# Gathered rows kept on chip between two stages, and a softmax laid over 80 partitions, in a four-layer graph network

**Profiler page.** The page is one execution under the profiler, slowest core; times in us unless marked ns, Lnnn a source line. Parts: engine busy times, 40 slices in busy tenths (PEclk is TensorE's granted clock), DMA queues, the critical chain, the costliest instruction groups (busy, mean ns, idle before and its releaser), DMA issues. The chain is left out here.

```text
span 2632.9 us, 40562 instructions
## 1 busy us (share of the span) xinstructions
PE 2122.5 (81%) x10406; PEld 1713.3 (65%) x10406; DVE 1660.8 (63%) x4694; ACT 1155.6 (44%) x2341; POOL 1339.7 (51%) x1008
## 2 busy tenths in 40 slices
PE   6789967549999998699999349946388777669998
PEld 4667745437777777588888248834366655558877
DVE  5747744457888886455555767735355555447777
ACT  1456645426556564311111114435366666554444
POOL 1456634377777773222221003368476666358886
PEclk9889987869999998799999669979699999889999
DMA  1044459878787782422222013369899999689998
GB/s 34 12 142 155 150 160 237 213 151 174 159 177 157 163 179 61 176 86 88 85 88 68 28 56 128 126 168 249 198 271 284 279 285 279 192 291 281 319 319 257
DMA packets 249600, 455.82 MB, mean 173 GB/s; under 512 B 41347, under 2 KB 43725, under 8 KB 249244
## 3 DMA queue, kind: packets, MB, share of 16 engines
q0 software_dynamic: 88240, 177.74, 35.0%
q1 hardware_dynamic: 161260, 276.95, 30.1%
HBM read 297.08 MB, written 157.49 MB: 173 GB/s over the span
## 5 line engine op out<-in xcount | busy, mean ns | idle before, releaser
L619 PE MATMUL e_ps<-e_m,e_same 128*128 128x256 f32 x320 | 100.5, 443 | 124.9 <-DVE e_carry L548 119.6
L699 POOL DMA_INDIRECT el_xs<-x,el_idx x40 | 40.8, 1021 | 289.9 <-DVE el_idx L785 286.7
L957 POOL TENSOR_TENSOR ea_biased<-ea_sums,ea_bias_row 128x512 f32<-128x512 f32 x40 | 52.1, 1303 | 250.4 <-ACT ea_sums L1037 250.4
L771 ACT ACTIVATE el_xT_hi<-el_psT 128x512 fp32r<-128x512 f32 x80 | 43.5, 595 | 308.3 <-PE el_psT L745 308.3
L1208 POOL DMA_INDIRECT nm_u<-x_sums,nm_idx x79 | 127.0, 1607 | 95.8 <-issue 55.1
L1196 POOL DMA_INDIRECT nm_x<-messages,nm_idx x79 | 130.3, 1649 | 85.6 <-DMA nm_x<-in_x_dram 68.9
L1461 POOL DMA_INDIRECT n_x<-attended,n_idx x79 | 122.3, 1548 | 99.5 <-issue 38.1
L619 PEld LDWEIGHTS e_ps<-e_m,e_same 128*128 128x128 f32 x320 | 63.5, 213 | 155.8 <-DVE e_carry L548 126.2
L1637 POOL DMA_INDIRECT n_v<-conv_sums,n_idx x79 | 123.6, 1564 | 49.5 <-DMA n_v<-conv_hidden 25.4
L624 PE MATMUL e_ps<-e_sums,e_carry 128*128 128x256 f32 x468 | 133.0, 410 | 15.7 <-ACT e_sums L587 15.7
L1467 POOL DMA_INDIRECT n_v<-x_sums,n_idx x79 | 122.3, 1549 | 44.3 <-issue 13.7
(11 more groups left out here) (328 smaller groups left out, 7022.7 us busy)
## 6 DMA issues: line engine op xcount, KB each, us to landing
n_x<-x SPq DMA_DIRECT2D x156, 256.0 KB, 9.4
x_sums<-e_sums SPq DMA_DIRECT2D x80, 256.0 KB, 4.4
nm_x<-in_x_dram SPq DMA_DIRECT2D x78, 256.0 KB, 4.5
x<-nm_y SPq DMA_DIRECT2D x78, 256.0 KB, 8.5
x<-n_x SPq DMA_DIRECT2D x78, 256.0 KB, 10.8
conv_hidden<-n_gz SPq DMA_DIRECT2D x78, 256.0 KB, 11.3
n_v<-conv_hidden SPq DMA_DIRECT2D x78, 256.0 KB, 7.7
out_dram<-n_y SPq DMA_DIRECT2D x78, 256.0 KB, 7.5
```

The source lines that it names most:

```text
L619: last[c] = nc.tensor.matmul(ps[c][s % B][:, 0:HALF], same[s][:, :], part[:, half[c]], start=n == 0, stop=alone and part is parts[-1])
```

**Timings so far.**

| | before |
|---|---|
| time, median of 3 (lowest to highest) | 2633.99 (2626.67 to 2655.96) |
| the profiled execution: time, and span of its trace | 2634.65, 2632.9 |
| TensorE matmul busy | 2122.5 (81%) |
| VectorE busy | 1660.8 (63%) |
| GpSimd busy | 1339.7 (51%) |
| ScalarE busy | 1155.6 (44%) |
| DMA queue q0 (issued by GpSimd): MB, share of the 16 engines | 177.74, 35.0% |
| DMA queue q1 (issued by SyncE): MB, share of the 16 engines | 276.95, 30.1% |

**Computes.**

```python
def _L0_gnn_ref(node_feats, edge_attrs, edge_feats, edge_index, ...):
    x0, x1 = _lin_irreps(x0, x1, W_up0, W_up1)        # 128 scalars, 128 x 3 vectors a node
    h = edge_feats
    for W in (W_mlp1, W_mlp2, W_mlp3):
        h = SILU_2MOM * silu(h @ W / sqrt(W.shape[0]))
    w1, w2, w3, w4 = split(h @ W_mlp4 / ..., 4)
    s0, s1 = x0[sender], x1[sender]
    p1 = w1 * s0 * y0;  p2 = (w2 * s0)[:, :, None] * y1[:, None, :]
    p3 = w3[:, :, None] * s1 * y0[:, None, :];  p4 = w4 * einsum('eum,em->eu', s1, y1) / SQRT3
    msg0 = segment_sum(concat(p1, p4), receiver);  msg1 = segment_sum(concat(p2, p3), receiver)
    return concat(_lin_irreps(msg0, msg1, W_out0, W_out1)) / AVG_NUM_NEIGHBORS

def _L1_gnn_ref(h, edge_index, W1, b1, W2, b2):
    x = h + segment_sum(h[send], rec)
    return relu(x @ W1 + b1) @ W2 + b2

def _L2_gnn_ref(x, edge_index, att_bias, ...):        # 8 heads of 64
    q, k, v = x @ Wq + bq, x @ Wk + bk, x @ Wv + bv
    logits = einsum('ehd,ehd->eh', q[rows] / 8, k[cols]) + att_bias
    p = exp(logits - segment_max(logits, rows)[rows])
    att = p / segment_sum(p, rows)[rows]
    return segment_sum(att[:, :, None] * v[cols], rows) @ Wo + bo

x = layernorm(x + L0(x, ...))      # x is 10000 x 512, float32; 5000 edges src -> dst
x = layernorm(x + L1(x, ...))
x = layernorm(x + L2(x, ...))
x = layernorm(x + L3(x, ...))      # two graph convolutions
```

**Change tried.**

- The 40 tiles of gathered rows get 80 KB on each partition (g.x_rows) and stay there until the first sums are done. The table x_edges, its 40 stores and its 40 loads are gone. In the sums the accumulating gather adds to these rows, and the layer norm is written over them.
- In edge_messages TensorE's program, and in the first sums the programs of GpSimd and TensorE, are unrolled over all 40 tiles. The other engines keep their loops. The lag from gather to sum is 6 tiles where it was 8.
- The logits stay as 128 x 4 x 8 x 10 and are turned at the start of edge_softmax to 80 rows (8 heads x 10 chunks) of 512. The scans run on these rows, twice for each direction: once to get what each chunk hands on, then again with what it receives. Between them the ends are turned onto one partition, scanned over the 80 rows, and turned back.
- Where neighbouring edges share a sender (joined, gap) is worked out in edge_logits, from keys loaded by 24 small DMAs. The output weight wo is loaded and split there too.

```diff
@@ -474,10 +475,10 @@
             same = [sb(f"same_parts{s}", [P, P], F32R) for s in range(S)]
             x_hi, x_lo = ([sb(f"{n}{s}", [P, D], F32R) for s in range(S)] for n in ("x_hi", "x_lo"))
         if normed:
-            lag = 8
...
@@ -504,12 +505,15 @@
                                              bounds_check=last_row, oob_is_err=False).then_inc(got_x[s], 16)
 
             def add_sums(i, s):
-                pool.wait_ge(comp_ready, i * S + s + 1)
-                hold(pool, got_x[s], i * 16 + 16, held)
-                nc.gpsimd.indirect_dma_start(x[s][:, :], None, comp, bass.IndirectOffsetOnAxis(comp_idx[:, s:s + 1], 0),
+                if in_order:
+                    hold(pool, comp_ready, i * S + s + 1, held)
+                else:
+                    pool.wait_ge(comp_ready, i * S + s + 1)
+                    hold(pool, got_x[s], i * 16 + 16, held)
+                nc.gpsimd.indirect_dma_start(g.x_rows[:, i * S + s, :] if in_order else x[s][:, :], None, comp, bass.IndirectOffsetOnAxis(comp_idx[:, s:s + 1], 0),
                                              bounds_check=last_sum, compute_op=ALU.add).then_inc(got_c[s], 16)
 
-            skewed(pool, ET, ([] if in_order else [(0, gather)]) + ([(2, add_sums)] if normed else []), S)
+            skewed(pool, ET, ([] if in_order else [(0, gather)]) + ([(lag - 6, add_sums)] if normed else []), S, peel=ET // S if in_order else 2)
 
...
@@ -528,8 +532,8 @@
 
             def measure(i, s):
                 t = i * S + s
-                dve.wait_ge(got_c[s], i * 16 + 16)
-                nc.vector.bn_stats(stats[:, s, :], x[s][:, :]).then_inc(measured, 1)
+                hold(dve, got_c[s], i * 16 + 16, held_dve)
+                nc.vector.bn_stats(stats[:, s, :], x_at(i, s)).then_inc(measured, 1)
 
...
@@ -573,10 +577,13 @@
 
             def apply(i, s):
                 t = i * S + s
-                act.wait_ge(coef_ready, t + 1)
-                if later(i):
-                    act.wait_ge(summed, t - S + 1)
-                nc.scalar.activation(m[s][:, :], x[s][:, :], ACT.Identity, bias=shift[:, s:s + 1],
+                if in_order:
+                    hold(act, coef_ready, t + 1, held_act)
+                else:
+                    act.wait_ge(coef_ready, t + 1)
+                    if later(i):
+                        act.wait_ge(summed, t - S + 1)
+                nc.scalar.activation(x_at(i, s) if in_order else m[s][:, :], x_at(i, s), ACT.Identity, bias=shift[:, s:s + 1],
                                      scale=(rdis if by_degree else rstd)[:, s:s + 1]).then_inc(m_ready, 1)
 
...
@@ -612,7 +619,7 @@
                 alone = isinstance(t, int) and t == 0
                 if not (isinstance(t, int) and t < B):
                     pe.wait_ge(emptied, t - B + 1)
-                parts = [m[s]] if normed else [x_hi[s], x_lo[s]]
+                parts = [g.x_rows[:, t, :]] if in_order else [m[s]] if normed else [x_hi[s], x_lo[s]]
                 last = [None, None]
                 for c in range(2):
                     for n, part in enumerate(parts):
@@ -625,7 +632,7 @@
                                                    start=False, stop=True)
                     last[c].then_inc(half_summed[c], 1)
 
-            skewed(pe, ET, [(lag, total)], S)
+            skewed(pe, ET, [(lag, total)], S, peel=ET // S if in_order else 2)
 
...
@@ -634,17 +641,11 @@
                 sp.wait_ge(emptied, t + 1)
                 sp.dma_start(out[bass.ds(t * P, P), :], sums[s][:, :]).then_inc(stored[s], 16)
 
-            def load(i, s):
-                t = i * S + s
-                if later(i):
-                    sp.wait_ge(m_ready, t - S + 1)
-                sp.dma_start(x[s][:, :], rows[bass.ds(t * P, P), :]).then_inc(got_x[s], 16)
-
             def load_weights(i, s):
                 if isinstance(i, int) and i * S + s == S - 1:
                     weights.load(sp)
 
-            skewed(sp, ET, ([(0, load)] if in_order else []) + [(0, load_weights), (lag, store)], S)
+            skewed(sp, ET, [(0, load_weights), (lag, store)], S)
             for s in range(S):
                 sp.wait_ge(stored[s], len(range(s, ET, S)) * 16)
...
@@ -663,17 +667,18 @@
         sem = lambda n: nc.alloc_semaphore(f"el_{n}")
         split = [split_weight(nc, ctx, n, w, KC, D) for n, w in zip(("wq", "wk", "wv"), weights)]
         w_parts = Weights(nc, ctx, split)
...
+            def joins():
+                dve.wait_ge(key_chunks, 3 * HEADS * 16)
+                nc.vector.tensor_tensor(g.joined[:, :], shared[:, 0:CHUNK + 1], shared[:, 1:CHUNK + 2], ALU.is_equal)\
+                  .then_inc(joins_ready, 1)
+                dve.wait_ge(joins_ready, 1)
+                nc.vector.tensor_scalar(g.gap[:, :], g.joined[:, :], 1.0, BIG, ALU.subtract, ALU.mult)
+                for b in range(2):
+                    nc.vector.tensor_reduce(g.whole[:, b:b + 1], g.joined[:, b:CHUNK + b], AX.X, ALU.min)
 
             def finish(i, s):
                 t, h = i * K + s, s % 2
...
@@ -812,13 +805,10 @@
                 dve.wait_ge(multiplied, t + 1)
                 if later(i):
                     dve.wait_ge(logit_ready, t - K + 1)
-                nc.vector.tensor_reduce(dots[:, s, :], prod[h][:, :].rearrange("p (h d) -> p h d", h=HEADS),
+                nc.vector.tensor_reduce(dots[:, s, :], q[h][:, :].rearrange("p (h d) -> p h d", h=HEADS),
                                         AX.X, ALU.add).then_inc(reduced, 1)
                 dve.wait_ge(reduced, t + 1)
-                if later(i):
-                    dve.wait_ge(logit_turned, t - K + 1)
-
-                nc.vector.scalar_tensor_tensor(logit[:, s, :], dots[:, s, :], float(DK) ** -0.5,
+                nc.vector.scalar_tensor_tensor(g.logits[:, s, :, bass.ds(i, 1)].rearrange("p h c -> p (h c)"), dots[:, s, :], float(DK) ** -0.5,
                                                g.rec[0][:, bass.ds(t, 1), 6:14].rearrange("p a b -> p (a b)"),
...
@@ -829,6 +819,10 @@
                     last = nc.vector.tensor_tensor(xT_lo[w][s % 2][:, :, :], psT[w][:, :, :],
                                                    xT_hi[w][s % 2][:, :, :].bitcast(F32), ALU.subtract)
                 last.then_inc(low, 1)
+                if isinstance(t, int) and t == K:
+                    w_next.lows(dve)
+                if isinstance(t, int) and t == K + 2:
+                    joins()
                 if not (isinstance(t, int) and t + K >= ET):
...
@@ -848,6 +842,15 @@
             sp.dma_start(g.key_dram[0].rearrange("(t p) -> t p", p=P), key_T[:, :]).then_inc(key_stored, 16)
             sp.wait_ge(key_stored, 16)
             sp.dma_start(g.key_row[:, 0, :], bias_rows(g.key_dram[0], EPAD)).then_inc(key_spread, 16)
+            sp.wait_ge(key_cleared, 1)
+            chunks = g.key_dram[0].rearrange("(c n) -> c n", n=CHUNK)
+            with nc.allow_non_contiguous_dma(reason="one key at each end of a chunk"):
+                for h in range(HEADS):
+                    sp.dma_start(shared[h * NCH:(h + 1) * NCH, 1:CHUNK + 1], chunks[:, :]).then_inc(key_chunks, 16)
+                    sp.dma_start(shared[h * NCH + 1:(h + 1) * NCH, 0:1], chunks[0:NCH - 1, CHUNK - 1:CHUNK]).then_inc(key_chunks, 16)
+                    sp.dma_start(shared[h * NCH:(h + 1) * NCH - 1, CHUNK + 1:CHUNK + 2], chunks[1:NCH, 0:1]).then_inc(key_chunks, 16)
+            sp.wait_ge(w_parts.low, 1)
+            w_next.load(sp)
 
...
-
-            nc.vector.memset(joined[:, 0:1], 0.0)
-            nc.vector.memset(joined[:, EPAD:EPAD + 1], 0.0)
-            link(nc.vector.tensor_tensor(joined[:, 1:EPAD], g.key_row[0:HEADS, 0, 1:EPAD],
-                                         g.key_row[0:HEADS, 0, 0:EPAD - 1], ALU.is_equal))
-            link(nc.vector.tensor_scalar(gap[:, :], joined[:, :], 1.0, BIG, ALU.subtract, ALU.mult))
-            link(nc.vector.tensor_tensor_scan(upto[:, :], gap[:, 0:EPAD], g.logits_T[:, :], -BIG, ALU.add, ALU.max))
-            link(nc.vector.tensor_tensor_scan(backwards(top), backwards(gap[:, 1:EPAD + 1]), backwards(upto),
-                                              -BIG, ALU.add, ALU.max))
-            nc.vector.tensor_tensor(p[:, :], g.logits_T[:, :], top[:, :], ALU.subtract).then_inc(centred, 1)
+            def both_ways(step, data, op0, op1, start, rows):
+                gate = g.gap if op0 == ALU.add else g.joined
+                nc.vector.tensor_tensor_scan(ahead[:, :], gate[:, 0:CHUNK], data, start, op0, op1)
+                nc.vector.tensor_tensor_scan(backwards(behind[:, :]), backwards(gate[:, 1:CHUNK + 1]), backwards(data),
+                                             start, op0, op1).then_inc(ends_ready, 1)
+                dve.wait_ge(ends_turned, step)
+                nc.vector.tensor_tensor_scan(before[:, 1:ROWS + 1], rows[:, 0, :], psE[:, 0, :], 0.0, op0, op1)
+                nc.vector.tensor_tensor_scan(backwards(after[:, 0:ROWS]), backwards(rows[:, 1, :]), backwards(psE[:, 1, :]),
```

(118 more changed lines are left out.)

66 lines of the change are left out of this document (28 added, 38 removed).

**Forecast.** Softmax was taken as bound by a VectorE chain, first sums by DMA, the message stage by TensorE. Savings of 50 + 42 + 3 + 6, about 101 us, gave 2533 us, between 2500 and 2567.

**After the run.** The edit saved 3.5% of the run time.

The changed kernel took 2548.49 us (median of 4 runs, 2544.51 to 2552.26), the kernel before 2640.15 us beside it (4 runs). The ratio is 0.9651, with a 95% interval of 0.959 to 0.9711: some 92 us less, between 76 and 108.

A forecast was written before the change was run, and what follows sets the result against it.

The forecast's parts named there:

- softmax 50: Softmax stage: one VectorE chain on 8 partitions, 75.4 us, becomes about 25 us on 80 partitions, 50 us saved.
- first sums 42: First sums: bound by DMA; dropping the loads takes 150 us to about 112, with a shorter start and lag 42 saved.
- message stage 3: Message stage: TensorE busy 209 of 213 us; removing stores gives nothing, unrolling at most 4 idle us; 3 us summed.
- logits 6: Logits stage: 40 small TensorE transposes go, about 6 us saved; new work hides in VectorE's slack.
- The forecast's rule: Softmax scans: time follows row length, so 10.81 us becomes 1.1 us on 80 partitions; eight scans take 9 us.
- the other steps: Softmax besides the scans: exchanges of chunk ends, transposes, exponential, reciprocal and product, together some 16 us.
- its reason: Message stage: TensorE is the bound, 209 of 213 us, so taking the stores away gives nothing.
- a shorter start: First sums: the start is shorter by a load and two tiles of lag; included in the 42 us, not sized separately.
- Bound by DMA, so scale by DMA work: First sums: DMA engines 92% busy; removed loads are about a quarter of the work, so 150 us become about 112.
- The other side named in the forecast: Whole kernel: no gain, 2640 us; chance 0.04 for within 1%, 0.01 for slower by over 1%.
- The first half: First sums: the accumulating gathers alone keep the DMA engines full; part of the 2640 us case, no separate chance.
- The second half: Message stage and first sums: loading longer unrolled programs holds up GpSimd and TensorE, eating the softmax's gain; 2640 us case.

**Why the prediction was right, and where one term was not.**

The forecast was 2533 us within 2500 to 2567, from a sum of about 101 us: softmax 50, first sums 42, message stage 3, logits 6. The kernel took 2548.49, and the traces, which are 87.6 us apart, give 54, 28.6, 0.9 and 4.3.

- **The main cause of the gain is the softmax on 80 partitions.** It was one chain on VectorE with rows of 5120 elements on 8 partitions: four scans of 10.81 us, two other passes of 5.48, one of 2.82. With rows of 512 a scan takes 1.2 us, and twice as many of them, two exchanges of chunk ends of about 1.6 us each, and the transposes still make a stage of 21.6 us instead of 75.4. With the old logits and softmax put back into the changed kernel it took 2610.88 us instead of 2548.49, and its trace lost 53.8 us in the softmax and 4.3 in the logits. Of the 54 us, 10.6 come from work moved to the logits stage and not from the shorter rows: a comparison of 5.48 us, the pass of 2.82 and 2.28 for weights. This is added up from the durations in the traces; no run moved that work alone. The forecast's rule, time by the length of a row and not by the number of elements, held; only the other steps, forecast at 16 us, were nearer 12. The Trainium skill, page "VectorE: DVE Perf Modes", section "Why `tensor_reduce` can't reduce along partition axis", says that each partition's lane is a pipeline of its own along the free dimension; the trace agrees, with 10.81 us for a scan of 40960 elements on 8 partitions and 1.22 us for as many on 80. The Trainium skill, page "DVE: opcode table, instruction layouts, handler registers and perf-mode slots", section "Datapath and trigger behaviour", says that the built-in scan runs at half throughput; the trace agrees, with 10.81 us for a scan and 5.48 for a subtraction of the same 8 x 5120 elements.
- **The message stage gave 0.9 us where 3 were put in the sum**, so next to nothing, as its reason said. TensorE was 209 of 213 us busy there before and after, while the DMA share fell from 0.47 to 0.31. From its first carry to its last it took 189.0 us in the kernel before, in that kernel with the programs unrolled, and in the changed one. Traffic taken away beside a full engine is worth nothing there.
- **The logits** lost their 40 transposes, 4.3 us where 6 were forecast, and hid the weights' load and split and the comparisons of keys, as forecast: the stage got shorter although VectorE now does 2.29 us for the weights and 0.68 and 0.43 for the keys in it.
- **The step that failed is the first sums' 42 us; 28.6 came.** That step said: the DMA engines are 92% busy, a quarter of their work goes, so 150 us become 112, and a shorter start adds some more. A quarter did go: share times length fell from 131.6 to 99.9 us, so by that rule the 150 us should have come near 112. The step's reason was wrong or incomplete in three ways.
  1. The shorter lag, counted as a gain, moved the load of the next stage's weights behind the first tile's store. ScalarE waited for them from 392 to 405 us and TensorE stood still for 14.3 us. With the weights loaded at the first step this wait fell to 1.9 us, and the stage was 6.5 us shorter in the trace. By whole times this is not settled (2543.18 us against 2548.49, with overlapping intervals).
  2. The shorter start was added to a stretch that already held the start. The 150 us began 14 us before TensorE's first product and ended 16 us behind its last. TensorE did begin 7.7 us earlier (386.8 against 394.5). But its run of sums, from the first product to the last, took 119.9 us before and fell to 98.9, or to 91.3 with the weights first. That is 28.6 less, a quarter of the run and not of 150. That this is why the sum came out too high is worked out from the traces, and no run tests it.
  3. "Bound by DMA, so scale by DMA work" was the wrong reason, even where it gave nearly the right number. With the 40 loads put back so that nothing waits for them, the stage grew by 14.8 us, and by 15.6 with the weights first. That is less than half of the 35.1 us between the kernel before (189.3) and the changed one with the weights first (154.2). The other 20 are not what the loads' traffic costs by itself: about the same 33.7 to 33.9 MB took 147 us in the kernel before, where each accumulating gather had to wait for its load, and 128 us where no gather waited for one. Unrolling alone brought 4 of them. The rest goes with the wait for the load, with the lag, or with the layer norm written in place; which of them, no run separates. The loads put back also read another table than the one just written and went to other memory, and SyncE's program was unrolled for them.

The range held because the softmax gave 4 us more than forecast and because a miss of 13 us is small beside 92. The other side named in the forecast was DMA engines kept full by the accumulating gathers alone, and longer programs holding up the engines. The first half did show: in the 50 us from 415 the DMA share is 1.07, as full as the 1.02 before. All the same a tile took 2.1 us there instead of 3.0. The second half did not come about: unrolling the same programs in the kernel before gave a ratio of 1.0007 (0.9984 to 1.0031).

**What to carry to other kernels.**

Look first for a chain on one engine that uses few partitions: cutting its rows into chunks, and scanning twice with a small exchange between, took 75 us to 22, though it does twice the scans; 11 of the 54 us saved came from work moved to an earlier stage. When a lag in a software pipeline changes, read again in what order each engine's queue issues the one-off work, such as the load of the next stage's weights; here it fell behind a store that waits for results. And a DMA share near 1 does not say that only traffic counts: put the transfers back without the wait, and see how much of the time returns.

**What the runs showed of the hardware that I had not expected.**

The DMA engines' busy share was no measure of what they could still move. In two steady stretches of 75 us of the same stage it read 1.02 at 255 GB/s and 1.09 at 299 GB/s, with three transfers of 256 KB a tile in both, though one of the three read another table in the second. A hole of 14.3 us on TensorE cost 6.5 us of a stage. Before they stood still, GpSimd had issued 11 gathers and TensorE had summed 3 tiles. Behind the hole TensorE did a tile in 1.73 us from 411 to 421, without a wait, against 2.1 us on average over the 50 us from 415 (191 matmuls).
